# Scores of a Taylor attention as pairs of 64-row tiles over two heads, in place of 128-row tiles over four

## The chip, the cores and the metric

One Trainium2 chip, all 8 of its cores. Each core runs the same program and writes 512 of the 4096 output tokens. The metric is the device time in microseconds of the slowest core. Engines: PE (TensorE), DVE (VectorE), ACT (ScalarE), POOL (GpSimd), SP (SyncE, which issues DMAs).

## What is computed

Two layers on x of 4096 tokens by 256. The change is in the first block, a causal linear attention with 16 heads, 16 features and 64 values per head:

```python
qf, kf = taylor_exp(q), taylor_exp(k)     # 1, x/2, x x^T / (4 sqrt 2)
for each chunk of 128 tokens:             # S, z: running sums over the chunks before
    attn = einsum('bhid,bhjd->bhij', qi, ki) * mask
    num = einsum('bhij,bhje->bhie', attn, vi) + einsum('bhid,bhde->bhie', qi, S)
    den = attn.sum(-1) + einsum('bhid,bhd->bhi', qi, z)
    yi = num / (den + EPS)
    S, z = S + kf^T v, z + sum kf
x = x + y @ Wo.T
```

Inside a chunk the product of the features is 1 + s + s*s/2 with s = q.k/4, which is half of (s + 1)^2 + 1; the kernel computes (s + 1)^2 + 1. After this come an FFN with blockwise FP4 rounding, a state-space block, softmax attention and a mixture of experts; none of them is changed.

## The kernel before

The stages run one after the other. `taylor_attention` is the first, and every core computes the whole of it: all 32 tiles of 128 tokens. Inside a stage each engine has its own list of instructions in a fixed order, tied together by semaphores.

The order is `TURN`, a list written out by hand: an item is a kind of work, a lag in tiles and a part. One turn does the outputs (`out`, two halves of 8 heads) and the joins to the state (`jn`, three parts) of tile i, the scores (`sc`, two halves) and the turned second-order features (`a`) of tile i + 1, the transposed keys and queries (`bk`, `bq`) of tile i + 2, and the projections (`xT`, `qk`, `v`) of tile i + 3, and it projects the tile before (`p`). PE works through the whole list, ACT through the copies that go with it. DVE has a list of its own, `STEPS`. Products that PE makes pass through a ring of three PSUM banks; `READ` says which semaphore frees an item's bank, and the item three places later waits for it.

Matrix products are made in three parts, with each operand split in a high part and a rest (`Halves`, `multiply`, L101 to L103); products with few columns use four 32-column matmuls (`multiply_by_columns`, L110).

The transposed queries and keys, `bq` and `bk`, stand as 128 rows by 512: 4 groups of 4 heads, each head with 32 rows (16 features, then rows that serve other products), and 128 tokens per group. For the scores, ACT copies the keys with a scale from column 2 of `count`, which is 1 on feature rows and 0 on the others, into `kbT.high` (L523), and DVE makes `kbT.rest` from the same PSUM bank (L363). The queries are laid out block-diagonally in `qbT_own`: for each group four blocks of 128 tokens, and block i holds head i's 32 rows; everything else is zero, which POOL writes once at the start (L308). Filling it takes ACT four copies of 32 rows (L517), behind a copy of everything to `qbT` (L513), and DVE four subtractions of 32 rows (L356), each of which waits for its copy. `scores` then multiplies a group's 128 rows of keys with 512 columns: four heads' scores at once in one PSUM bank, two groups a half.

ACT squares the two banks into `pk` (L538), DVE adds 1 and applies the causal mask (L398), and `outputs` uses 128 columns of `pk` per head as weights. PE's instructions around the scores: the first half stands behind the transposes of y (L676) and ahead of those of xn (L579); the second between two groups of transposes of `qa` (L613). The bank of the transposes of xn is freed by the first of two operations of L369 (`rest_of_y`). The bank of `bq` passes to the first transposes of y (L676).

In the FFN, the last of six pieces of the inner dimension of 704 has 64 rows. In softmax attention, scores (L2048) and maxima (L2038) are made by two matmuls on rows 0 to 49 and 64 to 113 (or 0 to 47 and 64 to 111), which write different PSUM banks.

Of the kernel before, what the change touches and what calls it, by code (L numbers as in the profile page):

```python
# [5 lines left out]
F32 = mybir.dt.float32  # L6
# [3 lines left out]
ALU = mybir.AluOpType  # L10
ACT = mybir.ActivationFunctionType
# [175 lines left out]
def taylor_attention(nc, g, a, quantized):  # L187
# [20 lines left out]
    UNITS = H + NG  # L208
    JOINS = [(0, 7), (7, 14), (14, UNITS)]
# [8 lines left out]
    with Scope(nc, "tay") as st:  # L218
        wqk, wv = Halves(st, "wqk", [P, KD, 2 * D]), Halves(st, "wv", [P, KD, V0])
        wo = Halves(st, "wo", [P, KY, D])  # L220
        count = st.sb("count", [P, 3])
# [9 lines left out]
        qbT_own = Halves(st, "qbT_own", [P, NG, G, P])  # L231
# [15 lines left out]
        q_part = st.sem("q_part")  # L247
        const_done = st.sem("const_done")
        NCONST = 3 + 3 + 2 + 2 + 2 + 2
# [10 lines left out]
        READ = {"xT": (x_rest, 1), "qk": (qk_moved, 1), "v": (v_moved, NV), "bq": (q_moved, 1), "bk": (k_rest, 1),  # L260
# [36 lines left out]
        def make_constants(pool):  # L297
# [9 lines left out]
            for t in (qbT_own.high, qbT_own.rest):  # L307
                done(pool.memset(t[:, :, :, :].bitcast(F32), 0.0))  # L308
# [10 lines left out]
        with nc.Block() as block:  # L319
# [14 lines left out]
            def _(dve):  # L334
# [17 lines left out]
                def rest_of_queries(n):  # L352
                    for i in range(G):
                        dve.wait_ge(*((q_part, n * (G - 1) + i + 1) if i < G - 1 else (q_moved, n + 1)))
                        r = slice(i * W, i * W + W)
                        last = dve.tensor_tensor(qbT_own.rest[r, :, i, :], qbT[n % 2][r, :, :],  # L356
                                                 qbT_own.high[r, :, i, :].bitcast(F32), ALU.subtract)
                    last.then_inc(q_rest, 1)
# [117 lines left out]
            def _(act):  # L476
# [29 lines left out]
                def turned_queries(n):  # L506
# [8 lines left out]
                    for i in range(G):  # L515
                        r = slice(i * W, i * W + W)
                        act.activation(qbT_own.high[r, :, i, :], new[r, :, :], ACT.Copy  # L517
                                       ).then_inc(q_part if i < G - 1 else q_moved, 1)
# [47 lines left out]
            def _(pe):  # L566
# [49 lines left out]
                def scores(n, half):  # L616
# [5 lines left out]
                    for b in range(2):  # L622
                        j = 2 * half + b
                        last = multiply(pe, sc[:, b, :], kbT.at(slice(None), j),
                                        [t.rearrange("p i t -> p (i t)") for t in qbT_own.at(slice(None), j)],
                                        True, True)
                    last.then_inc(sc_ready, 1)

                def outputs(n, half):
# [6 lines left out]
                    for s, b, h, to in heads:  # L636
                        last = multiply_by_columns(pe, to, pk[:, half, b, s * P:s * P + P],
# [1856 lines left out]
def feature_counts():  # L2494
# [4 lines left out]
    return np.stack([a, b, linear], axis=1)  # L2499
# [16 lines left out]
```

## Time and profile before

| | us |
|---|---|
| runs of the kernel before | 1941.46, 1956.97, 1961.76 (median 1956.97) |
| profiled execution, its time | 1964.3 |
| span of its slowest core (core 1) | 1962.6 |
| spans of the other cores | 1924.1 to 1954.8 |
| PE busy over the span | 1726.5 (88%) |
| DVE busy | 1564.6 (80%) |
| ACT busy | 900.6 (46%) |
| POOL busy | 400.2 (20%) |

The time is that of the whole execution; the span runs from the first to the last instruction of one core. Busy shares are averages over stages with different limits. A matmul's duration contains the way through the array, so matmuls overlap in the records: the pace of a group is read from the starts, not from durations. The first stage ends at about 797 us.

### The profile page before, as it was taken

What the parts mean: (1) busy time and instruction counts of PE and PEld (TensorE: products, weight loads), DVE (VectorE), ACT (ScalarE), POOL (GpSimd) and SP (SyncE); (2) the same over time, 40 slices, a digit from 0 to 9 for tenths busy, and PEclk for the clock granted to TensorE, in tenths of its full rate; (3) what the DMA queues carried; (4) which work ended last, traced back from release to release, by engine and by line L of the source; (5) the groups of instructions that cost most, each with busy time, mean ns of one, the idle gap of its engine ahead of it and who ended that gap; (6) DMA issues with size and microseconds to landing.
All of it is one profiled execution on the core that took longest, in us unless ns stands there. A gap on an engine that the chain in (4) does not pass through costs nothing. (4 is left out here: it accounts for less than half of the span.)

```text
span 1962.6 us, 54465 instructions; the slowest of 8 cores (1924.1 to 1962.6 us)
## 1 busy us (share of the span) xinstructions
PE 1726.5 (88%) x23708; PEld 1276.9 (65%) x23708; DVE 1564.6 (80%) x2557; ACT 900.6 (46%) x1402; POOL 400.2 (20%) x354
## 2 busy tenths in 40 slices
PE   6999999999999999677878889998584999999977
PEld 4777787888787877577777777776571333333433
DVE  6988888888887877699999848778576579999927
ACT  5444444444444442323222265453461467777761
POOL 2000000000000000378787615342200000000000
PEclk9999999999999999789999999998795579999988
DMA  4000000000000000300000000000046122223000
GB/s 142 3 3 14 13 13 14 17 13 16 13 6 3 3 3 4 92 1 1 1 1 1 1 20 1 0 1 1 22 172 145 21 42 42 42 49 55 2 2 11
DMA packets 33085, 49.22 MB, mean 25 GB/s; under 512 B 6712, under 2 KB 24768, under 8 KB 31296
## 3 DMA queue, kind: packets, MB, share of 16 engines
q1 hardware_dynamic: 32560, 44.85, 9.6%
q8 instruction: 189, 3.10, 0.7%
q10 hardware_dynamic: 288, 0.89, 0.2%
q14 instruction: 48, 0.39, 0.1%
HBM read 33.13 MB, written 12.32 MB: 23 GB/s over the span
## 5 line engine op out<-in xcount | busy, mean ns | idle before, releaser
L1984 DVE TENSOR_REDUCE soft_pm<-soft_ring 128x1 f32<-128x1024 f32 x256 | 310.4, 1222 | 64.6 <-PE soft_ring L2038 62.4
L1973 ACT ACTIVATE soft_pk<-soft_ring 128x1024 f32<-128x1024 f32 x256 | 260.2, 1025 | 145.4 <-PE soft_ring L2048 145.2
L538 ACT ACTIVATE tay_pk<-tay_sc 128x1024 f32<-128x1024 f32 x64 | 65.7, 1026 | 270.7 <-PE tay_ob L110 269.0
L2074 PE MATMUL soft_acc<-soft_pk,x_V 128*32 128x256 f32 x2048 | 175.6, 423 | 2.1 <-ACT soft_pk L1973 0.9
L530 ACT ACTIVATE tay_qaT<-tay_ring 128x512 f32<-128x512 f32 x128 | 74.7, 601 | 104.2 <-PE tay_ring L613 104.2
L101 PE MATMUL ffn_y<-f_wdT_high,ffn_hqT_high 128*128 128x256 f32 x192 | 67.4, 351 | 47.7 <-DVE ffn_hqT_rest L1028 47.1
L2048 PE MATMUL soft_ring<-soft_q,soft_k 50*128 50x512 f32 x384 | 101.7, 527 | 0.7
L356 DVE TENSOR_TENSOR tay_qbT_own_rest<-tay_qbT,tay_qbT_own_high 32x512 fp32r<-32x512 f32 x128 | 87.4, 683 | 17.4 <-ACT tay_qbT_own_high L517 16.1
L2038 PE MATMUL soft_ring<-soft_k,soft_q 48*128 48x512 f32 x384 | 95.8, 498 | 5.8 <-ACT soft_pk L1973 4.2
L746 POOL TENSOR_TENSOR tay_piece<-tay_piece,tay_inv 128x256 f32<-128x256 f32 (+1 forms) x18 | 11.0, 610 | 421.2 <-DVE tay_inv L742 421.2
L2074 PEld LDWEIGHTS soft_acc<-soft_pk,x_V 128*32 128x32 f32 x2048 | 43.6, 112 | 81.5 <-issue 70.8
L110 PE MATMUL tay_jn<-tay_vt,tay_ka 128*32 128x65 f32 x3968 | 79.3, 222 | 16.9 <-issue 7.0
L2048 PEld LDWEIGHTS soft_ring<-soft_q,soft_k 50*128 50x128 f32 x384 | 37.9, 194 | 85.8 <-issue 56.1
L110 PEld LDWEIGHTS tay_jn<-tay_vt,tay_ka 128*32 128x32 f32 x3968 | 66.6, 110 | 34.2 <-issue 24.9
L2217 POOL MEMSET moe_before<- 128x64 f32 x1 | 0.2, 151 | 425.2 <-POOLq L2104 425.2
L1098 ACT ACTIVATE ffn_hqT_high<-ffn_h 128x512 fp32r<-128x512 f32 x32 | 19.1, 598 | 143.8 <-PE ffn_h L1150 143.8
L613 PE MATMUL tay_ring<-all_ident,tay_qa 128*128 128x128 f32 x512 | 81.3, 281 | 1.0 <-DVE tay_qa L391 0.4
L101 PEld LDWEIGHTS ffn_y<-f_wdT_high,ffn_hqT_high 128*128 128x128 f32 x192 | 41.7, 217 | 59.5 <-DVE ffn_hqT_rest L1028 53.5
L110 PE MATMUL tay_ob<-tay_S,tay_qaT 128*32 128x65 f32 x3968 | 70.4, 220 | 10.4 <-issue 10.4
L1585 POOL TENSOR_TENSOR ssm_yT_rest<-ssm_y,ssm_yT_high 128x512 fp32r<-128x512 f32 x32 | 51.9, 1646 | 131.9 <-ACT ssm_yT_high L1421 131.9
L398 DVE SCALAR_TENSOR_TENSOR tay_pk<-tay_pk,tay_mask 128x1024 f32<-128x1024 f32 x64 | 77.8, 1216 | 0.0
L101 PE MATMUL tay_ring<-tay_wo_high,tay_yT_high 128*128 128x256 f32 x256 | 75.5, 295 | 1.7 <-DVE tay_yT_rest L369 1.5
(462 smaller groups left out, 5198.2 us busy)
## 6 DMA issues: line engine op xcount, KB each, us to landing
soft_k<-k SPq DMA_DIRECT2D x72, 128.0 KB, 4.0
k<-pj_parts SPq DMA_DIRECT2D x16, 512.0 KB, 3.2
x_X<-in_x SPq DMA_DIRECT2D x3, 1024.0 KB, 15.7
soft_q<-q SPq DMA_DIRECT2D x93, 32.0 KB, 3.7
quantized<-tay_piece SPq DMA_DIRECT2D x18, 128.0 KB, 1.7
ffn_quant<-quantized SPq DMA_DIRECT2D x6, 384.0 KB, 5.5
x_k<-k SPq DMA_DIRECT2D x18, 128.0 KB, 3.9
x_we<-in_We SPq DMA_DIRECT2D x2, 1024.0 KB
```

Of the source, the lines that this page charges most:

```text
L101: pe.matmul(out, a_high, b_high, start=start, stop=False)
L110: last = pe.matmul(out[c:c + Q], lhsT[:, c:c + Q], rhs, start=start, stop=stop, skip_group_check=True)
L356: last = dve.tensor_tensor(qbT_own.rest[r, :, i, :], qbT[n % 2][r, :, :], qbT_own.high[r, :, i, :].bitcast(F32), ALU.subtract)
L398: dve.scalar_tensor_tensor(p, p, 1.0, mask[:, :].unsqueeze(1).to_broadcast([P, HALF, P]), ALU.add, ALU.mult).then_inc(masked, 1)
L530: act.activation(qaT[n % 2][:, part * G:part * G + G, :], ring[:, BANK["a", n, part], :].rearrange("p (j t) -> p j t", t=P), ACT.Copy).the ...
L538: act.activation(pk[:, half, :, :], sc[:, :, :], ACT.Square, bias=1.0).then_inc(squared, 1)
L613: last = pe.transpose(to[:, j * P:j * P + P], qa[:, part * G + j, :], g.ident[:, :])
L1973: act.activation(pk[:, t % 2, 2 * half:2 * half + 2, :], ring[:, SLOT["sc", t, half], :, :], ACT.Exp).then_inc(exp_done, 1)
L1984: dve.tensor_reduce(pm[h % 2][:, qt, kb:kb + 1], ring[:, SLOT["max", h, qt, kb], :, :], axis=AX.XY, op=ALU.max).then_inc(max_done, 1)
L2038: last = pe.matmul(to[:, r, :], qst[i][rows, qt * P:qt * P + P], kst[i][rows, kb * BLK:kb * BLK + BLK], start=True, stop=True)
L2048: last = pe.matmul(to[:, r, :], kst[h % SLOTS][rows, key:key + P], qst[h % SLOTS][rows, :], start=True, stop=True)
L2074: last = pe.matmul(acc[CG * j:CG * j + CG, QUERIES[part]], g.V[:, tile, h, :], pk[:, t % 2, j, QUERIES[part]], start=s == 0 and part == 0, ...
```

## The change

`qbT_own` becomes half as wide: for each group of four heads two blocks instead of four. Block i holds the heads i and i + 2 of the group, so rows 0 to 63 and rows 64 to 127 each contain a block-diagonal pair of heads. Each half of the rows is a tile of its own: per group and part of the product there are two matmuls of 64 rows and 256 columns, which write different banks of `sc`. Matmuls of the scores: 12 a half instead of 6, with as many weight loads.

The blocks are filled by operations on all 128 rows: ACT copies PSUM times column 3 + i of `count`, and DVE multiplies PSUM by the same column and subtracts. The two new columns are 1 on the feature rows of the heads of block i and 0 elsewhere, so no zeros need to stand there first: the two memsets of POOL are left out. The signals of the first three copies are gone; the bank of `bq` is freed by `q_rest`, DVE's signal, instead of `q_moved`, ACT's. `pk` holds the heads in another order, which `weights_of` follows.

```diff
+    ROW_TILES, HALF_ROWS, PAIR = 2, 64, 2
+    PAIR_MASK = 3
-        count = st.sb("count", [P, 3])
+        count = st.sb("count", [P, 3 + PAIR])
-        qbT_own = Halves(st, "qbT_own", [P, NG, G, P])
+        qbT_own = Halves(st, "qbT_own", [P, NG, PAIR, P])
-        NCONST = 3 + 3 + 2 + 2 + 2 + 2
+        NCONST = 3 + 3 + 2 + 2 + 2
-        READ = {"xT": (x_rest, 1), "qk": (qk_moved, 1), "v": (v_moved, NV), "bq": (q_moved, 1), "bk": (k_rest, 1),
+        READ = {"xT": (x_rest, 1), "qk": (qk_moved, 1), "v": (v_moved, NV), "bq": (q_rest, 1), "bk": (k_rest, 1),
...
-            for t in (qbT_own.high, qbT_own.rest):
-                done(pool.memset(t[:, :, :, :].bitcast(F32), 0.0))
...
                 def rest_of_queries(n):
-                    for i in range(G):
-                        dve.wait_ge(*((q_part, n * (G - 1) + i + 1) if i < G - 1 else (q_moved, n + 1)))
-                        r = slice(i * W, i * W + W)
-                        last = dve.tensor_tensor(qbT_own.rest[r, :, i, :], qbT[n % 2][r, :, :],
-                                                 qbT_own.high[r, :, i, :].bitcast(F32), ALU.subtract)
+                    new = ring[:, BANK["bq", n, 0], :].rearrange("p (j t) -> p j t", t=P)
+                    dve.wait_ge(q_moved, n + 1)
+                    for i in range(PAIR):
+                        last = dve.scalar_tensor_tensor(qbT_own.rest[:, :, i, :], new,
+                                                        count[:, PAIR_MASK + i:PAIR_MASK + i + 1],
+                                                        qbT_own.high[:, :, i, :].bitcast(F32), ALU.mult, ALU.subtract)
                     last.then_inc(q_rest, 1)
...
-                    for i in range(G):
-                        r = slice(i * W, i * W + W)
-                        act.activation(qbT_own.high[r, :, i, :], new[r, :, :], ACT.Copy
-                                       ).then_inc(q_part if i < G - 1 else q_moved, 1)
+                    for i in range(PAIR):
+                        last = act.activation(qbT_own.high[:, :, i, :], new, ACT.Copy,
+                                              scale=count[:, PAIR_MASK + i:PAIR_MASK + i + 1])
+                    last.then_inc(q_moved, 1)
...
                         j = 2 * half + b
-                        last = multiply(pe, sc[:, b, :], kbT.at(slice(None), j),
-                                        [t.rearrange("p i t -> p (i t)") for t in qbT_own.at(slice(None), j)],
-                                        True, True)
+                        for part, (keys, queries) in enumerate(((kbT.high, qbT_own.high), (kbT.high, qbT_own.rest),
+                                                                (kbT.rest, qbT_own.high))):
+                            for r in range(ROW_TILES):
+                                rows = slice(r * HALF_ROWS, (r + 1) * HALF_ROWS)
+                                last = pe.matmul(sc[:, r, b * PAIR * P:(b + 1) * PAIR * P], keys[rows, j, :],
+                                                 queries[rows, j, :, :].rearrange("p i t -> p (i t)"),
+                                                 start=part == 0, stop=part == 2, skip_group_check=True)
                     last.then_inc(sc_ready, 1)
+
+                def weights_of(half, h):
+                    b, r, i = h % HALF // G, h % G // PAIR, h % PAIR
+                    first = (b * PAIR + i) * P
+                    return pk[:, half, r, first:first + P]
...
-                        last = multiply_by_columns(pe, to, pk[:, half, b, s * P:s * P + P],
+                        last = multiply_by_columns(pe, to, weights_of(half, h),
                                                    columns(vt[n % 3], h), s == 0, n == 0)
...
-    return np.stack([a, b, linear], axis=1)
+    pair = [linear * (np.arange(P) // 32 % 2 == i) for i in range(2)]
+    return np.stack([a, b, linear, *pair], axis=1).astype(np.float32)
```

## Rows read from the trace of the kernel before

**Rows 1.** Busy time by stretch, steady first stage: stretch, length, engines, clock, DMA

```profile
90.00:742.00 652.00, 625.47 (x14632) 521.84 (x14631) 546.51 (x914) 289.44 (x515) 34.87 (x54) 1.00 0.04 10
```

**Rows 2.** The same view for two successive turns: PE, PEld, DVE, ACT, POOL

```profile
355.32:378.30 22.98, 22.66 (x538) 19.12 (x537) 20.31 (x36) 10.67 (x19) 1.98 (x3) 1.00 0.05 14
378.30:402.18 23.88, 23.28 (x539) 19.23 (x537) 20.39 (x36) 10.69 (x19) 1.98 (x3) 1.00 0.04 11
```

**Rows 3.** Timeline of PE, first half of the scores: start, duration, instruction

```profile
376.67 0.60 PE L676 MATMUL tay_ring<-all_ident,tay_y 128*128 128x128 f32 x4
377.02 0.48 PE L101 MATMUL tay_sc<-tay_qbT_own_high,tay_kbT_high 128*128 128x512 f32 x1
...
378.27 0.40 PE L103 MATMUL tay_sc<-tay_qbT_own_high,tay_kbT_rest 128*128 128x512 f32 x1
378.51 0.38 PE L579 MATMUL tay_ring<-all_ident,tay_xn 128*128 128x128 f32 x2
```

**Rows 4.** Line L579, 90 to 742 us: weight loads, and whom PE waited for

```profile
L579 PEld LDWEIGHTS tay_ring<-all_ident,tay_xn x54: 137/139/148, 89.9 to 714.2; 128*128 128x128 f32 x54
...
  DVE tay_yT_rest L369: 6.0, 15
```

**Rows 5.** Waits, 90 to 742 us: who <- whom, us in total, times, longest

```profile
PE tay_ob L110 <- issue: 13.7, 11, 1.8
```

**Rows 6.** Timeline of PE in softmax attention: at 2.4 GHz, and at 1.2 GHz

```profile
1601.05 0.51 PE L2048 MATMUL soft_ring<-soft_q,soft_k 50*128 50x512 f32 x2
1601.39 0.40 PE L2038 MATMUL soft_ring<-x_k,soft_q 48*128 48x512 f32 x2
```

```profile
1478.95 1.65 PE L2038 MATMUL soft_ring<-x_k,soft_q 48*128 48x512 f32 x6 [11.80 <-DMA soft_q<-q]
```

**Rows 7.** Timeline of PE in the FFN, around the piece of 64 rows

```profile
883.04 0.28 PE L103 MATMUL ffn_y<-f_wdT_high,ffn_hqT_rest 128*128 128x256 f32 x1
883.25 0.39 PE L101 MATMUL ffn_y<-f_wdT_high,ffn_hqT_high 64*128 64x256 f32 x1
883.48 0.28 PE L102 MATMUL ffn_y<-f_wdT_rest,ffn_hqT_high 64*128 64x256 f32 x1
883.60 0.27 PE L103 MATMUL ffn_y<-f_wdT_high,ffn_hqT_rest 64*128 64x256 f32 x1
883.80 0.76 PE L1150 MATMUL ffn_h<-all_ident,ffn_hq 128*128 128x128 f32 x5
```

**Rows 8.** Timeline of PE: transposes behind the scores, and behind a join

```profile
364.43 0.60 PE L613 MATMUL tay_ring<-all_ident,tay_qa 128*128 128x128 f32 x4
...
368.61 0.66 PE L613 MATMUL tay_ring<-all_ident,tay_qa 128*128 128x128 f32 x4
```

**Rows 9.** Timeline of ACT, keys and queries

```profile
369.88 0.70 ACT L523 ACTIVATE tay_kbT_high<-tay_ring,tay_count 128x512 fp32r<-128x512 f32 x1
370.45 0.62 ACT L530 ACTIVATE tay_qaT<-tay_ring 128x512 f32<-128x512 f32 x1
...
371.41 2.42 ACT L517 ACTIVATE tay_qbT_own_high<-tay_ring 32x512 fp32r<-32x512 f32 x4
```

**Rows 10.** Timeline of DVE, keys, queries and turned y (in brackets: idle before, releaser)

```profile
370.81 0.74 DVE L363 SCALAR_TENSOR_TENSOR tay_kbT_rest<-tay_ring,tay_count,tay_kbT_high 128x512 fp32r<-128x512 f32 x1
372.02 2.77 DVE L356 TENSOR_TENSOR tay_qbT_own_rest<-tay_qbT,tay_qbT_own_high 32x512 fp32r<-32x512 f32 x4 [0.47 <-ACT tay_qbT_own_high L517]
...
377.56 1.29 DVE L369 TENSOR_TENSOR tay_yT_rest<-tay_ring,tay_yT_high 128x512 fp32r<-128x512 f32 x2
```

**Rows 11.** Timeline of PE: the first transposes of y

```profile
374.83 0.60 PE L676 MATMUL tay_ring<-all_ident,tay_y 128*128 128x128 f32 x4
```

**Rows 12.** Timeline of POOL: the last of its constants

```profile
12.00 0.29 POOL L311 TENSOR_SCALAR_AFFINE_SELECT tay_mask<-tay_mask 128x128 f32<-128x128 f32 x1
```

**Rows 13.** Busy time by stretch, start of softmax attention: core 0, then core 1

```profile
1464.00:1587.00 123.00, 92.10 (x778) 36.91 (x778) 94.50 (x95) 57.49 (x58) 2.72 (x6) 0.78 0.46 88
...
1464.00:1587.00 123.00, 93.27 (x489) 33.82 (x487) 71.89 (x73) 38.94 (x40) 2.71 (x6) 0.53 0.40 88
```

More of the change, by code:

```diff
@@ L246, in taylor_attention @@
         x_rest, q_rest, k_rest, y_rest = (st.sem(n + "_rest") for n in ("x", "q", "k", "y"))
-        q_part = st.sem("q_part")
         const_done = st.sem("const_done")
-        NCONST = 3 + 3 + 2 + 2 + 2 + 2
+        NCONST = 3 + 3 + 2 + 2 + 2
         xn_done, lin_done, qa_done, ka_done, masked, y_done, s_done, x_done, den_done = (st.sem(n) for n in (
```

## The prediction

> **What bounds the kernel now.** I read the busy time by stretch first. In the steady part of the first stage, 652 us long, TensorE is busy for 625 us with its clock fully granted, VectorE for 547 and ScalarE for 289 [rows 1]. Two turns (one token tile each) follow: 22.98 us and 23.88 us, nearly the same work in both, and PE busy for all but 0.3 and 0.6 us [rows 2]. So TensorE's stream of instructions sets the pace, and what shortens it counts 32 times. Next I read the timeline of the shorter turn. A half of the scores, six 128-row matmuls of 512 columns, runs from 377.02 to 378.51, where the transposes of xn start: 1.49 us, 0.23 to 0.24 us a matmul [rows 3]. VectorE is the other thing to see: the bank of these transposes is released by the first of two operations of L369, which ends at 377.56 + 0.69 = 378.25 (0.69 us each, the second starts 0.60 behind the first) [rows 10], and the transposes' weight load comes at 378.30, where the next turn begins [rows 2]. The two engines arrive there abreast, and in 15 places PE is the one that waits, 6.0 us in all with its loads [rows 4]. A gain on PE ahead of L579 is therefore worth something only if VectorE's chain up to L369 shortens too.
>
> The average turn is (714.2 - 89.9) / 26 = 24.0 us [rows 4], 1.0 more than the shortest. That 1.0 us is stops in the long runs of 32-column matmuls at L110. They are put down to "issue": in the outputs alone 11 of them with 13.7 us in the steady part, the longest 1.8 [rows 5]; those in the joins come on top. No buffer is waited for there; I take them for the supply of instructions.
>
> **The scores on PE.** Per half it was 6 matmuls of 512 columns; it is 12 of 256 on 64 rows, in 6 pairs. The trace holds no pair of 256 columns, but both halves of the question. In softmax attention, pairs of 48 or 50 rows in either half of the array with 512 columns take 0.51 us from first start to last end [rows 6], hardly more than the 0.48 us of one alone [rows 3]: pairs run side by side. In the FFN the last piece has 64 rows and 256 columns: inside it a matmul follows at 0.12 us, weight load hidden [rows 7]. So I take 0.12 us for a pair. That piece also shows what it costs to go from 128 rows to 64 and back: entry 0.21 instead of 0.12 us (+0.09), the next start 0.23 instead of 0.12, as the second load is not hidden (+0.11), exit 0.20 instead of 0.12 (+0.08), and a group of four transposes after a change of form takes 0.66 instead of 0.60 us [rows 7, 8] (+0.06). Per half, from the last transpose ahead of it (377.00, as four start 0.11 apart) to an undisturbed transpose behind it, before: 0.02 + 1.49 = 1.51. After: 0.20 to the first pair, 0.23 to the second, 4 x 0.12 to the sixth, 0.20 to the transposes, 0.06 in them: 1.17. That saves 0.34 us of the 0.7 us that halving the columns alone would give; the rest goes into four changes of form a turn that are not there today, since transposes stand on both sides of both halves. Bounds: 0.69 saved if changes of form were free, 0.38 lost if pairs don't run side by side (12 x 0.12 in place of 6).
>
> The Trainium skill's page "TensorEngine Tiling (Array Packing)", section Key Properties, says that changing the tiling mode drains the engine; its table of speedups gives up to 2x for a contraction of 64. By the table alone the saving would be 0.7 us a half, 45 us in all, 1912; the rows above, with the drain in them, halve it.
>
> **ScalarE and VectorE for the queries.** ScalarE: four copies on 32 rows, 2.42 us from 371.41, become two of full height with a scale from count. That is L523's form: 0.70 us, and the next operation starts 0.57 after it [rows 9]. Done at 371.41 + 0.57 + 0.70 = 372.68, at most 372.81. VectorE: four subtractions, 372.02 + 2.77 = 374.79, become two of L363's form, 0.74 us each [rows 10]. But it no longer starts behind ScalarE's first copy: the one signal comes after both. Start 372.7 to 372.8, end 374.1 to 374.3. So VectorE does 1.3 us less work and ends 0.45 to 0.7 us earlier; the rest turns into waiting for ScalarE. I take 0.6. What follows (add_state, last_products, L369) moves up by as much, since the joins, qk and turned y that it needs are done by then.
>
> Added wait: the ring's bank of the turned queries is now free at VectorE's end, not ScalarE's. The next on it is yT's first part on PE, at 374.83 [rows 11]. With q_rest at 374.1 to 374.3 it does not wait, by 0.5 us; behind it are v, yT, the scores. In turns with a stop in jn ahead of it the cover is thinner, at most 0.1 us a turn lost.
>
> **The sum of a turn.** Second half of the scores (between jn and out): PE alone sets it, -0.34. First half (ahead of L579): PE -0.34, VectorE -0.45 to -0.7, so -0.34 where both were abreast, and up to -0.6 where PE waited for L369. Shortest turn 22.98 - 0.68 = 22.3. Over the 26 measured turns: 26 x 0.68 = 17.7. In 15 of them, with the wait at L579 [rows 4], 0.2 more each, 3.0. In the 11 with a stop in the outputs right behind L579 [rows 5] I expect its end to be tied to when PE's queue got past L579, which is VectorE's time: 0.2 more, 2.2. The six further tiles at either end 0.6 each, 3.6. Against that, a turn has 24 PE instructions more (12 loads, 12 matmuls) on 1,075 [rows 2]; at 1.0 us of stops a turn this adds 0.02 each, 0.7 in all. Sum 17.7 + 3.0 + 2.2 + 3.6 - 0.7 = 26 us.
>
> At nothing: the two memsets left out on POOL, since POOL's constants end at 12.29 [rows 12] and the waits for them stand behind the splitting of the weights (L343); the DMA of count, 20 bytes a row instead of 12; masking, squaring and the outputs' loads keep their shapes and only read other columns of pk. The later stages are untouched.
>
> The profiled execution is 1964.3 us (its span 1962.6), so 1938 by it; the median of the runs shown is 1956.97, 7 less, so 1931. One thing blurs this. Softmax attention begins at the lower clock, 1.2 GHz, for a time that differs by core: 0.53 granted on core 1 and 0.78 on core 0 over the same 123 us [rows 13], and these two end 34 us apart. This is outside the change and moves the slowest core by 10 us either way. A measurement of this kernel tells about 1% (20 us) from no change.
>
> **Rivals.**
> A. The stops take the gain. Faster scores bring PE sooner to the runs at L110; if the next instructions come at a time of their own, what the second half saves is stood out there. For it: 1.0 us a turn already goes there [rows 4, 5]. Against it: the second half stands ahead of 288 matmuls and loads of the outputs in which, in the turns shown, PE runs through [rows 2]. Half the gain left: -13 us, 1944.
> B. Loads of the pairs aren't hidden. Two consecutive pairs stand 0.34 apart in attention, for 0.23 of columns [rows 6]. Pitch 0.23 in place of 0.12: 0.20 + 5 x 0.23 + 0.20 + 0.06 = 1.61 against 1.51, so +0.1 a half on PE; with VectorE's shorter chain about +4 us, 1961. Against it: three pairs at the lower clock take 1.65 us [rows 6], where unhidden loads would need some 1.8, and those 0.34 hold a wait for another engine. The Trainium skill's page "TensorE: Matmul & The Clock Gate", section The mechanism, bears on this one: it lets a load overlap running matmuls of other row groups, or go to the background buffer. If only the first were so, B would hold.
> C, slower: pairs of these matmuls don't run side by side, as both read columns at 256 a time and alternate loads between them. Then a half is 0.38 longer, a turn 0.76, 32 turns +24 us: 1981. It decides as soon as a pair takes over 0.19 us (0.57 + 5 x 0.19 = 1.52 a half). Against it: attention's pairs of 512 columns, which alternate loads in the same way, don't do so [rows 6].
>
> **Chances.** Forecast 0.68 (own range 1918 to 1943), A 0.17, B 0.10, C 0.05. The time is the forecast's, 1931. The range goes from 1914 (changes of form cheaper, a luckier attention) to 1950 (A and an unlucky attention), which leaves out B, C and little else. Faster by over 1% (under 1937): most of the forecast, 0.66. Within 1%: the rest of it, A, B, 0.29. Slower: 0.05.
>
> **What would show it.** On PE, a half of the scores as 12 matmuls in 6 pairs 0.12 apart, and 1.15 us, not 1.49, from the first to the next transposes; L613 behind it at 0.66. ScalarE's two copies at 0.70, VectorE's two at 0.74 with 1.1 to 1.3 us of waiting ahead of them, 0.47 today [rows 10]. Shortest turn 22.3, mean 23.1 to 23.2. The stage ends 26 us sooner, the other stages last as long. Wrong if pairs are 0.2 apart, if L676 waits for VectorE, or if "issue" at L110 grows by over 0.3 us a turn.

## The result, and the profile after

The changed kernel takes 1922.22 us (median of 4 runs, 1914.31 to 1929.97) against 1959.37 us for the kernel before (4 runs beside them, 1941.46 to 1972.38): a ratio of 0.9856, 95% interval 0.9808 to 0.9904. The forecast was 1931 in a range of 1914 to 1950. The profiled execution took 1924.64 us. In some executions of any of these kernels the cores of one die show a lower granted clock and take longer; ratios here compare the others alone, so this one is not the quotient of the two medians (0.981).

The view of the cores shows how far one execution's span is from a clean measure:

```profile
core: us from the first to the last instruction, mean granted TensorE clock
...
core 1: 1899.1 us, clock 0.952
core 2: 1922.9 us, clock 0.938
```

The two do the same work and end 24 us apart. What differs is the time that TensorE spends at 1.2 GHz in the stages behind the first: 176 us on core 1, 238 on core 2, as in the kernel before [rows 13]. In the first stage it is 0 to 7 us on every core, and 3 to 10 in the kernel before. So I compare kernels by the first stage: the time from its first to its last matmul, as a mean over the eight cores of the profiled execution. Before it is 777.1 us (772.9 to 780.0), after 749.1 (747.1 to 751.4), so 28.0 us less. The rest of the span is 1149.3 us before and 1143.7 after, as means over cores that differ by 31 and by 28 us among themselves; I read nothing from that difference.

Busy time by stretch, core 2: the steady part, then the shortest turn.

```profile
90.00:710.00 620.00, 595.62 (x14743) 499.56 (x14745) 501.22 (x852) 260.11 (x458) 34.85 (x54) 1.00 0.04 10
382.00:404.33 22.33, 22.01 (x552) 18.44 (x550) 19.01 (x34) 9.63 (x18) 1.98 (x3) 1.00 0.05 15
```

The shortest turn is 22.33 us in place of 22.98 [rows 2]. PE is still busy for all but 0.3 us of it. VectorE lost 1.3 us (20.31 to 19.01) and ScalarE 1.0, but they don't set the length. PE's timeline of the first half of the scores, up to the outputs:

```profile
405.57 0.39 PE L103 MATMUL tay_ring<-tay_wv_high,tay_xnT_rest 128*128 128x512 f32 x1
405.80 0.60 PE L685 MATMUL tay_ring<-all_ident,tay_y 128*128 128x128 f32 x4
406.33 0.39 PE L628 MATMUL tay_sc<-tay_qbT_own_high,tay_kbT_high 64*128 64x256 f32 x2
406.55 0.28 PE L628 MATMUL tay_sc<-tay_qbT_own_rest,tay_kbT_high 64*128 64x256 f32 x2
406.67 0.28 PE L628 MATMUL tay_sc<-tay_qbT_own_high,tay_kbT_rest 64*128 64x256 f32 x2
406.79 0.28 PE L628 MATMUL tay_sc<-tay_qbT_own_high,tay_kbT_high 64*128 64x256 f32 x2
406.91 0.28 PE L628 MATMUL tay_sc<-tay_qbT_own_rest,tay_kbT_high 64*128 64x256 f32 x2
407.03 0.28 PE L628 MATMUL tay_sc<-tay_qbT_own_high,tay_kbT_rest 64*128 64x256 f32 x2
407.24 0.44 PE L579 MATMUL tay_ring<-all_ident,tay_xn 128*128 128x128 f32 x2
```

Six pairs stand where six matmuls stood: 0.91 us from the first to L579, in place of 1.49 [rows 3]. The second pair comes 0.22 behind the first, the four others 0.12 apart, L579 0.21 behind the last, each as the sum had it. What VectorE does for the queries and for L369 (start, duration, instruction, idle time before it):

```profile
400.00 0.74 DVE L363 SCALAR_TENSOR_TENSOR tay_kbT_rest<-tay_ring,tay_count,tay_kbT_high 128x512 fp32r<-128x512 f32 x1
401.94 1.41 DVE L355 SCALAR_TENSOR_TENSOR tay_qbT_own_rest<-tay_ring,tay_count,tay_qbT_own_high 128x512 fp32r<-128x512 f32 x2 [1.20 <-ACT tay_qbT_own_high L516]
403.27 0.34 DVE L431 SCALAR_TENSOR_TENSOR tay_S<-tay_jn,tay_count,tay_S 128x130 f32<-128x130 f32 x1
403.53 1.98 DVE L431 SCALAR_TENSOR_TENSOR tay_SB<-tay_jn,tay_count,tay_SB 32x260 f32<-32x260 f32 x4
405.54 0.43 DVE L382 TENSOR_TENSOR tay_lin<-tay_lin 128x256 f32<-128x256 f32 x1
405.99 0.69 DVE L369 TENSOR_TENSOR tay_yT_rest<-tay_ring,tay_yT_high 128x512 fp32r<-128x512 f32 x1
407.12 0.69 DVE L369 TENSOR_TENSOR tay_yT_rest<-tay_ring,tay_yT_high 128x512 fp32r<-128x512 f32 x1 [0.43 <-ACT tay_yT_high L545]
```

L355 waits 1.20 us for both of ScalarE's copies, where its predecessor waited 0.47 for one [rows 10]. From the start of L363 to the end of the queries' rest it is 3.35 us now and was 3.98 [rows 10], so 0.63 less. The first L369 ends at 406.68, 0.56 ahead of L579. The bank of the turned queries, now freed by q_rest, holds nothing up: q_rest comes at 403.35, and L685, which needs it, starts at 403.97 without a wait:

```profile
403.97 0.60 PE L685 MATMUL tay_ring<-all_ident,tay_y 128*128 128x128 f32 x4
```

Line L579 from 90 to 710 us, its weight loads and whom PE waited for, and then all of PE's waits there (who, for whom, us in total, times, longest):

```profile
L579 PEld LDWEIGHTS tay_ring<-all_ident,tay_xn x52: 137/140/143, 107.6 to 684.3; 128*128 128x128 f32 x52
...
its engine sat idle before it (us, times) until:
who waited for it (us, times):
```

```profile
PE tay_ob L110 <- issue: 12.4, 11, 1.6
PE tay_jn L110 <- DVE tay_S L431: 5.7, 15, 0.8
PE tay_jn L110 <- issue: 5.1, 10, 0.8
```

Nothing stands behind "until": the 15 waits at L579 [rows 4] are gone. From 107.6 to 684.3 it is 25 turns of 23.07 us, against 24.0 before. The stops in the outputs are there as before (12.4 us, [rows 5]: 13.7). And one wait catches the eye that the prediction never named, for VectorE's adding of the state (L431), 5.7 us; it is no work of the change, as the kernel before has 5.2 us of it on the same core in the same stretch.

### The profile page after: what moved, and what is told of

It is laid out like the page before. It is cut to its first block and busy times, and to the rows that moved or that the text cites. A ratio compares the mean times of both kernels' runs of the same rounds, so it can differ in the third digit from the quotient of the medians.

```text
span 1922.9 us, 55102 instructions; the slowest of 8 cores (1899.1 to 1922.9 us)
## 1 busy us (share of the span) xinstructions
PE 1685.0 (88%) x24092; PEld 1248.2 (65%) x24092; DVE 1522.0 (79%) x2493; ACT 867.4 (45%) x1338; POOL 396.9 (21%) x352
## 5 line engine op out<-in xcount | busy, mean ns | idle before, releaser
L110 PE MATMUL tay_jn<-tay_vt,tay_ka 128*32 128x65 f32 x3968 | 79.7, 221 | 16.1 <-DVE tay_S L431 6.1
L110 PEld LDWEIGHTS tay_jn<-tay_vt,tay_ka 128*32 128x32 f32 x3968 | 67.2, 110 | 33.0 <-issue 24.4
L613 PE MATMUL tay_ring<-all_ident,tay_qa 128*128 128x128 f32 x512 | 83.1, 285 | 0.7 <-issue 0.6
L110 PE MATMUL tay_ob<-tay_S,tay_qaT 128*32 128x65 f32 x3968 | 71.5, 220 | 11.4 <-issue 11.2
L355 DVE SCALAR_TENSOR_TENSOR tay_qbT_own_rest<-tay_ring,tay_count,tay_qbT_own_high 128x512 fp32r<-128x512 f32 x64 | 45.1, 747 | 38.2 <-ACT tay_qbT_own_high L516 38.2
```

The source lines that it names most:

```text
L110: last = pe.matmul(out[c:c + Q], lhsT[:, c:c + Q], rhs, start=start, stop=stop, skip_group_check=True)
L613: last = pe.transpose(to[:, j * P:j * P + P], qa[:, part * G + j, :], g.ident[:, :])
```

## The experiments

For each kernel I took the same figures from its profiled execution, all as means over the eight cores. A turn runs from one L579 to the next; "slack" is the time from the end of the first L369 to the start of L579; the wait at L579 is the time from the start of the matmul ahead of it to its own, over what that takes where nothing is waited for (0.23 us behind 128-row matmuls of 512 columns, 0.12 in e3, 0.21 in the others); a stop is a gap of over 0.5 us between two matmuls of the outputs (tay_ob, L110), summed from 90 us to the last turn. The runs were made on several chips, one profiled execution each.

```
kernel                        first   shortest  mean   slack at  wait at  stops in
                              stage   turn      turn   L579      L579     tay_ob
before                        777.1   22.97     23.95  0.16       2.5     15.0
b1_before_products_later      769.6   22.97     23.69  0.52       0.0     11.9
e2_half_the_filling           757.0   22.97     23.33  1.41       0.0      2.4
e1_fill_by_rows               761.4   22.58     23.42  0.06      10.6     12.8
changed                       749.1   22.31     23.05  0.42       0.0     12.9
changed, once more (r1)       747.3   22.31     23.02  0.43       0.0     11.8
e5_tile_after_tile            747.7   22.32     23.00  0.43       0.0     11.4
e4_one_row_tile               783.1   23.72     24.12  1.12       0.0      4.7
e3_whole_rows                 734.8   21.63     22.62  0.21       2.1     15.1
v4_products_later             743.6   22.31     22.85  0.87       0.0      7.3
v1_state_first                739.9   21.97     22.78  0.22       0.0     11.9
v5_state_and_products         735.5   21.97     22.63  0.67       0.0      7.3
v6_scores_before_outputs_too  731.6   21.82     22.51  0.73       0.0      7.7
```

**The changed kernel once more.**

> The changed kernel once more, as it is, to see how far the numbers of the first stage repeat on another chip or another day: shortest turn 22.31 us to 0.02, mean turn 23.05 to 0.1, first stage 749 to 3, all as means over the eight cores; the stages after it within 20 us.

It repeats: the shortest turn to 0.01 us, the mean turn to 0.03, the stage to 2 us, the stops in the outputs to 1.1. What differs by clearly more than that in the table is read as real; one repetition is a thin measure of it. Of the whole kernel's three times here, 1918.72 to 1965.4 us, the profiled one is 1918.72, inside the 1914.31 to 1929.97 of the first measurement.

**The scores without the new filling.**

> The changed kernel with the old filling: eight operations of 32 rows instead of four of the whole height; the scores stay pairs of 64-row tiles. My theory (two parts that are joined: shorter scores free PE, and the shorter filling keeps VectorE from taking the freed time back): the filling is as long as before, so the first half of the scores still finds VectorE's copy at the same moment of VectorE's chain (7.3 us from the first outputs' copy to the end of q's rest, where the change made it 6.65) while PE arrives 0.3 us earlier: L579 waits for VectorE in most turns, and about 0.3 us a turn of the gain is gone: turns of 23.3 to 23.5 us, the kernel 8 to 14 us slower than the changed one, 1931 to 1937, that is 0.985 to 0.993 of the kernel before. Rival A (the scores alone did it, the filling is hidden under PE wherever it is): no wait at L579 for VectorE, turns of 23.05 us, and the same time as the changed kernel, 0.9856 of before. Rival B (the filling did it, the scores gave nothing): the time of before.

```
                     for i in range(G):
                         r = slice(i * W, i * W + W)
                         act.activation(qbT_own.high[r, :, i % PAIR, :], new[r, :, :], ACT.Copy
...
                         last = dve.tensor_tensor(qbT_own.rest[r, :, i % PAIR, :], qbT[n % 2][r, :, :],
                                                  qbT_own.high[r, :, i % PAIR, :].bitcast(F32), ALU.subtract)
```

The ratio is 0.9924 of before (0.9876 to 0.9971), and the first stage is 12.3 us longer than in the changed kernel. The waits of PE from 90 to 690 us, core 3:

```profile
PE tay_ob L110 <- issue: 9.6, 9, 1.5
PE tay_ring L581 <- DVE tay_yT_rest L371: 8.0, 23, 0.6
```

L581 is L579 here. It waits in nearly every turn, as my theory had it; the shortest turn is 22.58, so of the 0.66 us that the change takes off it, 0.39 are left. The scores alone are worth 15.7 us of the stage, with the filling 28.0. Rival A, that the filling is hidden wherever it is, falls, and so does rival B, that the scores gave nothing.

**The filling without the scores.**

> The kernel before with its scores over four heads, but only heads 0 and 1 of each group of four are copied in and have their rest taken (four operations of 32 rows a turn instead of eight); the queries of the two other heads stay zero, so their scores are left out of the computation while PE's instructions all stay. My theory: PE bounds the turn, so the shorter filling only takes the 15 waits at L579 for VectorE (6.0 us in all over the stage, some of them in the shadow of a later wait): 3 to 6 us faster than the kernel before, shortest turn unchanged at 23.0 us. Rival B (the filling bounded the turn): the shortest turn falls by 0.5 us or more, and the kernel is 15 us or more faster.

```
...
-                    for i in range(G):
+                    for i in range(2):
                         r = slice(i * W, i * W + W)
                         act.activation(qbT_own.high[r, :, i, :], new[r, :, :], ACT.Copy
-                                       ).then_inc(q_part if i < G - 1 else q_moved, 1)
+                                       ).then_inc(q_part if i < 1 else q_moved, 1)
```

This kernel leaves out the scores of two heads in four; PE's instructions all stay. Both theories missed. The shortest turn stays, 22.97, so PE bounds it as I said. But the stage is 20.1 us shorter, not 3 to 6, and the ratio 0.9887 (0.9833 to 0.994). The waits of PE from 90 to 690 us, core 0:

```profile
PE tay_jn L110 <- DVE tay_S L431: 5.8, 16, 1.1
PE tay_jn L110 <- issue: 5.7, 10, 0.9
PE tay_ob L110 <- issue: 2.0, 4, 0.7
```

The stops in the outputs are 4 with 2.0 us; in the kernel before it is 10 with 11.9 on the same core and stretch. PE's program is the same, instruction for instruction. So the waits at L579, 2.5 us, are not the whole of what VectorE's lateness costs: the stops behind it hang on it too. It is not the filling of the change: this one is done 1.25 us sooner (slack 1.41 in place of 0.16), that of the change about 0.6. No run has the change's filling with the old scores. The next two runs were made to separate this from other things that a shorter filling changes.

**Only the order of VectorE's work.**

> The kernel before, unchanged in its scores and in its filling, with one edit in VectorE's order: the last products (0.43 us, L382) go between the two copies of yT's rest in place of ahead of both, so that the first copy, which L579 waits for, is done 0.4 us earlier. My theory now (formed on the runs with the old filling and with half of it): a wait at L579 costs twice, once itself, and once because PE's queue, held at that wait, doesn't run ahead to ask for its next instructions, so that the 32-column matmuls of the outputs run dry behind it, 1.2 to 2 us each time. Then this edit does what half of the filling did without touching the filling: the waits at L579 go (3.3 us of a stage), and the stops in the outputs fall from 15 us to under 6: mean turn 23.3 to 23.5 us against 23.95, shortest turn unchanged at 22.97, the first stage 14 to 20 us shorter, the kernel 0.989 to 0.993 of before. Rival A (the stops come from how full VectorE and ScalarE are, or from how many instructions they fetch, and not from the wait): the waits go, 3 us are gained, the stops in the outputs stay at 13 to 15 us. Rival B (the stops are where a boundary of 256 instructions happens to fall): the same as rival A.

> The same edit of VectorE's order in the changed kernel. There L579 has no wait left, but yT's rest is done only 0.6 us ahead of it; with the edit it is 1.0 us ahead. My theory (how far PE's queue can run ahead at L579 sets the stops in the outputs): the stops in the outputs, 12.9 us of a stage, fall to 2 to 6, mean turn 22.65 to 22.8 us against 23.05, shortest turn unchanged at 22.3, 7 to 11 us faster than the changed kernel. Rival (only a wait that PE itself feels brings stops): no change, turns of 23.05 us.

```
-                         (add_state, 0, (2,)), (last_products, 3, ()), (rest_of_y, 0, (0,)),
-                         (rest_of_y, 0, (1,))]
+                         (add_state, 0, (2,)), (rest_of_y, 0, (0,)), (last_products, 3, ()),
+                         (rest_of_y, 0, (1,))]
```

In both kernels VectorE does the same operations, and PE's program is untouched; the first L369 comes 0.4 us sooner and L382 later. In the kernel before the stage fell by 7.5 us: half of what I expected, more than rival A's 3. The ratio of the whole, 0.9955 (0.9899 to 1.0011), does not tell it from no change. The waits went, 2.5 us, and the stops lost 3.1, to 11.9, where under 6 was expected. In the changed kernel, where there is no wait at L579 to take away, the stops fell from 12.9 to 7.3 (expected: 2 to 6), the mean turn to 22.85 (22.65 to 22.8) and the stage by 5.5 us (7 to 11): the right way, and less than expected each time; its rival, no change, falls. The whole kernel's times scatter here (1912.42 to 1994.5 us, 4 runs) and give no ratio, so this one rests on the first stage. There the clock was as in the other kernels (1.2 GHz for 3 to 10 us), also on core 2, whose span is 1940.0 us for 289 us at 1.2 GHz in the later stages. PE's waits from 90 to 690 us, core 2 of v4:

```profile
PE tay_ob L110 <- issue: 7.4, 11, 1.2
PE tay_jn L110 <- issue: 5.6, 10, 0.9
```

Set in the order of their slack, 0.06 to 0.22 us of slack go with 11.9 to 15.1 us of stops, 0.42 to 0.52 with 11.4 to 12.9, 0.67 to 0.87 with 7.3 to 7.7, 1.12 with 4.7, 1.41 with 2.4. From half a microsecond on the stops fall with the slack; below that slack alone doesn't tell them apart (v1 has 11.9 and e3 15.1 us at the same 0.2). That is where my expectation for b1 went wrong: with 0.52 of slack it could not do what e2 did with 1.41. e4 (below) fits in although it makes PE slower and leaves VectorE's work alone, so less work on VectorE is not needed for fewer stops.

The packets of the queue that brings PE's instructions (q8; PE issues 256 instructions from one packet to the next, on average) tell how. In the kernel before and in e2, with the same program, I counted the instructions that PE had issued when each packet started, on core 0. For most of the 35 packets between 187 and 377 us the two agree within 40; packets 33, 37 and 50 start 140, 166 and 114 instructions later in the kernel before. Behind just these three it has stops in the outputs, which end at 234.8, 259.4 and 331.0 us; e2 has none behind 33 and 37, and behind 50 one of 0.69 us in place of 1.46. And in all of the 262 stops of this kind in before, changed, e2 and v4, PE goes on 2.2 to 2.9 us (median 2.5) after the last packet began. The outputs use 128 instructions in 0.94 us, so 2.5 us are 340 of them, over a packet's worth. My reading, which no run shows directly: a queue that has been held at L579 asks late, and the outputs run dry. How far it reads ahead, and by what it is held when PE itself doesn't wait, these counts don't show. The stops in the joins (6.6 to 8.1 us in every kernel) don't follow this slack and stay unexplained.

**The two prices on PE: forms, and running side by side.**

> The changed kernel, but from tile 1 of the tokens on each pair of 64-row matmuls is one matmul over all 128 rows and 256 columns: it adds two heads' scores of different halves into one bank and leaves the second bank unwritten. It holds half the columns of a pair taken in turn, and no change of the tile's form. My theory: a change of form costs at entry (0.09 us over the pitch and 0.11 of a load that nothing hides) and at exit (0.08 us), so without it a half of the scores takes 0.3 to 0.35 us less, the turn 0.6 to 0.7 us less: shortest turn 21.6 to 21.8 us if PE still bounds it, 15 to 19 us faster than the changed kernel; and if VectorE's chain takes over, waits at L579 appear and less than that is gained. Rival (the form costs nothing beyond what a load always costs): the three matmuls at 0.117 us each are as long as the three pairs, and the turn stays at 22.3 us.

> The changed kernel with both matmuls of each pair on rows 0 to 63 (the second repeats the first head pair's product and leaves the heads of rows 64 to 127 out of the scores), so that the two cannot run side by side; instructions and columns are those of the changed kernel. My theory (the gain comes from two tiles that run at the same time): six matmuls of 256 columns one behind the other, 0.107 us and a load each, in place of three pitches of 0.117: a half takes 0.4 to 0.7 us more, the turn 0.8 to 1.4 us, shortest turn 23.1 to 23.7, the kernel 22 to 38 us slower than the changed one, 1944 to 1960. Rival (the gain is only that of fewer instructions, 24 instead of 32 a turn or so, and not of running side by side): the turn stays near 22.3 and the time near 1922.

```
e3:  for r in range(ROW_TILES if n == 0 else 1):
         rows = slice(r * HALF_ROWS, (r + 1) * HALF_ROWS) if n == 0 else slice(0, P)
e4:  for r in range(ROW_TILES):
         rows = slice(0, HALF_ROWS)
```

e3, timeline of PE, core 6: the last transposes, the first and the last of the six matmuls, and what follows.

```profile
402.36 0.60 PE L685 MATMUL tay_ring<-all_ident,tay_y 128*128 128x128 f32 x4
402.71 0.36 PE L628 MATMUL tay_sc<-tay_qbT_own_high,tay_kbT_high 128*128 128x256 f32 x1
402.91 0.28 PE L628 MATMUL tay_sc<-tay_qbT_own_rest,tay_kbT_high 128*128 128x256 f32 x1
...
403.38 0.28 PE L628 MATMUL tay_sc<-tay_qbT_own_high,tay_kbT_rest 128*128 128x256 f32 x1
403.70 0.44 PE L579 MATMUL tay_ring<-all_ident,tay_xn 128*128 128x128 f32 x2
```

Without a change of form the first score starts 0.35 us behind the first transpose, with it 0.53 (406.33 - 405.80): entry costs 0.18. The turn is 21.63, 0.68 us less, which is 0.34 a half, all as expected (21.6 to 21.8). But L579 is now up against VectorE: in the turn shown it comes 0.32 us behind the last matmul, where 0.12 is its pace without a wait, and over the stage it waits 2.1 us. The slack is halved, and the stops are 15.1 us in place of 12.9. The mean turn gains only 0.43, the stage 14.3 where 15 to 19 was expected. So a gain on PE is partly handed back, in waits for certain; that the stops rise through the slack is not shown, since v1 has as little slack and 11.9 us of them. This kernel is wrong in its scores: it adds those of two heads.

The Trainium skill's page "TensorEngine Tiling (Array Packing)", section Key Properties, says that changing the tiling mode drains the engine; the 0.34 us a half is what two such changes came to here.

e4, the same timeline, core 2:

```profile
386.87 0.66 PE L613 MATMUL tay_ring<-all_ident,tay_qa 128*128 128x128 f32 x4
387.45 0.50 PE L628 MATMUL tay_sc<-tay_qbT_own_high,tay_kbT_high 64*128 64x256 f32 x2
387.79 0.39 PE L628 MATMUL tay_sc<-tay_qbT_own_rest,tay_kbT_high 64*128 64x256 f32 x2
...
388.74 0.40 PE L628 MATMUL tay_sc<-tay_qbT_own_high,tay_kbT_rest 64*128 64x256 f32 x2
389.07 0.66 PE L613 MATMUL tay_ring<-all_ident,tay_qa 128*128 128x128 f32 x4
```

Two matmuls on the same rows take 0.24 us, a pair on different rows 0.12. A half is 1.62 us, against 0.91, the shortest turn 23.72 (expected: 23.1 to 23.7), and the stage 34.0 us longer than in the changed kernel (22 to 38) and 6 longer than in the kernel before. That is rival C of the prediction made real: running side by side is what pays for the change. The loads are hidden here too (0.12 us a matmul, of which 256 columns at 2.4 GHz are 0.107), so an unhidden load, rival B, isn't what separates the two kernels. This kernel leaves out the scores of half the heads.

**The order of the two tiles.**

> The changed kernel with the three matmuls of one 64-row tile in a row, then the three of the other (the tile outside, the parts inside), so that neighbours in PE's queue use the same rows except once in three. My theory (two tiles run side by side only if the matmul that follows is on the other rows): of the five borders inside a product one allows it instead of three, a half takes 0.2 to 0.5 us more, shortest turn 22.7 to 23.3 us against 22.31. Rival (PE looks further ahead than one instruction): the turn stays at 22.31.

```
-                        for part, (keys, queries) in enumerate(...):
-                            for r in range(ROW_TILES):
...
+                        for r in range(ROW_TILES):
...
+                            for part, (keys, queries) in enumerate(...):
...
```

```profile
383.87 0.39 PE L628 MATMUL tay_sc<-tay_qbT_own_high,tay_kbT_high 64*128 64x256 f32 x2
384.09 0.29 PE L628 MATMUL tay_sc<-tay_qbT_own_rest,tay_kbT_high 64*128 64x256 f32 x2
384.21 0.28 PE L628 MATMUL tay_sc<-tay_qbT_own_high,tay_kbT_rest 64*128 64x256 f32 x2
```

My theory falls. On core 4 (above) the program issues three matmuls of one tile, then three of the other, and the timeline, which is in order of start, shows them in pairs all the same, 0.12 us apart. The turn is 22.32 us.

**Where the next wait was.**

> The changed kernel with another edit of VectorE's order: the second part of the state is added ahead of the second mask, so that the third run of state matmuls (tay_jn) doesn't wait for L431. My theory: the wait of 0.32 to 0.39 us a turn goes, and by the same rule part of the stops in tay_jn (7.8 us of a stage): mean turn 22.5 to 22.75, shortest turn 21.9 to 22.0, 8 to 14 us faster than the changed kernel. Rival A: what is taken from this wait comes back at L579 or at a later wait for VectorE: no change. Rival B: only the wait goes, the stops in tay_jn stay: mean turn 22.7.

> Both edits of VectorE's order in the changed kernel. My theory: their gains add up, mean turn 22.1 to 22.4 us against 23.05, the first stage 18 to 26 us shorter than that of the changed kernel, the kernel 0.973 to 0.978 of before. Rival (VectorE's chain from the first outputs to yT's rest is the bound by then, and takes the freed time back): waits at L579 of 0.2 us or more a turn, mean turn 22.5 or more.

> The changed kernel with both edits of VectorE's order, and in PE's order the second half of the scores after the transposes of a's second part, so that the outputs follow it: between transposes on one side only, one change of the tile's form a turn less, if the outputs' 32-column tiles are another form anyway. My theory (a change of form costs 0.08 to 0.1 us over the pitch, and the first weight load behind it 0.11): shortest turn 21.75 to 21.9 us against 21.97, mean turn 22.4 to 22.6, the first stage 2 to 6 us shorter than with VectorE's two edits alone, the kernel 0.971 to 0.976 of before. Rival (the exit into 32-column matmuls costs as much as the exit into transposes): shortest turn 21.97 as before it.

```
-                         (keep_causal, 1, (1,)), (add_state, 0, (1,)), (rest_of_keys, 2, ()), (rest_of_queries, 2, ()),
+                         (add_state, 0, (1,)), (keep_causal, 1, (1,)), (rest_of_keys, 2, ()), (rest_of_queries, 2, ()),
v6 as well:
-         ... ("jn", 0, 0), ("a", 1, 0), ("sc", 1, 1), ("a", 1, 1), ("out", 0, 1), ...
+         ... ("jn", 0, 0), ("a", 1, 0), ("a", 1, 1), ("sc", 1, 1), ("out", 0, 1), ...
```

v1 starts from this row of the changed kernel (core 2), in which a run of joins stands behind VectorE:

```profile
400.24 0.44 PE L110 MATMUL tay_jn<-tay_vt,tay_ka 128*32 128x65 f32 x16 [0.32 <-DVE tay_S L431]
```

With the state added ahead of the mask the shortest turn falls to 21.97, the stage by 9.2 us. PE's waits from 90 to 690 us, core 2 of v1:

```profile
PE tay_ob L110 <- issue: 11.2, 12, 1.4
PE tay_jn L110 <- issue: 5.1, 10, 1.0
...
PE tay_ring L101 <- DVE tay_kbT_rest L363: 0.9, 3, 0.4
```

The wait for L431 is gone, the stops are not, and the mean turn is 22.78, so rival B of that run was nearer (22.7). Both orders together (v5) give 735.5 us, 13.6 less than the changed kernel, about the sum of the two alone (9.2 and 5.5), where 18 to 26 was hoped for, and a ratio to before of 0.9737 (0.9649 to 0.9825). The mean turn, 22.63, is where that run's rival had it (22.5 or more), but the waits at L579 that the rival wanted did not come. v6 puts the scores between transposes and outputs and saves one change of form a turn: shortest turn 21.82, within the expected 21.75 to 21.9. Its ratio to before is 0.9734 (0.9674 to 0.9794), and its profiled execution, 1910.28 us, is below all four of the changed kernel. That it beats v5 rests on the first stage alone (731.6 against 735.5 us).

## Why the prediction came out, point by point

**PE bounds the turn, VectorE stands abreast at L579: right.** e2 leaves the shortest turn at 22.97, so it is PE's. e1 shows that without the shorter filling L579 waits in nearly every turn and 12.3 of the 28.0 us are gone. What the change's filling is worth without the new scores was not measured; e2's 20.1 us come from a filling that ends 0.6 us sooner still.

**Price of the pairs: right as a sum, with two of its parts booked wrongly.** 0.23, four times 0.12 and 0.20 were forecast, 0.22, 0.12 and 0.21 measured; transposes behind a change take 0.66 (e4's row of L613). The shortest turn was to be 22.3 and is 22.31. The bounds were measured as well: free changes of form save 0.34 a half more (e3, bound 0.35), and pairs that don't run side by side cost 0.71 a half (e4). But the prediction put 0.11 us, the unhidden second load, to the change of form, and said that before a matmul took 0.23 to 0.24 throughout. In e3, without a change of form, the second matmul still comes 0.20 behind the first (402.91 - 402.71), and in the kernel before 0.32:

```profile
377.34 0.40 PE L102 MATMUL tay_sc<-tay_qbT_own_rest,tay_kbT_high 128*128 128x512 f32 x1
```

So some 0.08 us of it is paid without a change of form too. What the two changes of form add is 0.18 at the entry (forecast: 0.09), 0.02 at the second load (0.11), 0.08 to 0.09 at the exit (0.08) and 0.06 in the transposes (0.06): 0.34 us, as forecast. The two errors cancel, since the row of the FFN from which they were read holds both effects. The list of what would show the step had a slip: it gave 1.15 us from the first pair to the next transposes, where its own terms add to 0.91, which is what stands in the timeline.

**ScalarE and VectorE: right.** 0.45 to 0.7 us sooner, 0.6 taken, 0.63 measured; the wait ahead of L355 is 1.20 (1.1 to 1.3 forecast). L685 doesn't wait for q_rest.

**The sum: 26 us forecast, 28.0 measured in the first stage.** The part of the shortest turn is 26 x 0.66 = 17.2, for 17.7. What goes beyond it, 26 x (0.90 - 0.66) = 6.2, was put at 3.0 + 2.2 - 0.7 = 4.5, which was too small. By the table the wait at L579 gave 2.5 of it (forecast: 3.0) and the stops in the outputs 2.1 (2.2, and 3.2 by r1); 1.6 are left, which I can't place, and the 0.7 to be lost is not to be seen. Another 4.6 are left for the tiles at the ends, for 3.6. That the stops would not grow with 24 more instructions a turn held; the rule behind it, an end tied to when the queue gets past L579, points the right way, but the lever was far larger than I saw. With 1.4 us of slack 12.6 of the 15.0 us of stops go (e2). The change itself raised the slack only from 0.16 to 0.42, since PE took most of what VectorE gained, and below half a microsecond the stops hardly follow the slack.

**Rival A**, that the stops take the gain: false for this change (15.0 to 12.9 us), though in e3 they rose by 2.2. **B and C**: the pairs are 0.12 apart. e4 shows what C would have been: on PE 0.75 us a turn over the kernel before (22.97 to 23.72; 0.76 was worked out), but only 0.17 in the mean turn and 6 us in the stage, where I had 24, because the later PE gives VectorE 1.12 us of slack, and the wait at L579 and 10.3 us of stops go. C was priced without that.

**The step to 1931.** By the ratio the change takes 28.2 us off the 1956.97 (19 to 38 by its interval), which is 1928.8 and agrees with the first stage's 28.0. The median of the four runs, 1922.22, lies 6.6 below that, within what the later stages move from core to core; I can't resolve that part.

## What to carry over

An engine that is 0.1 us early at a wait and one that is 1 us early look the same in a list of waits, but not in time: where long runs of short instructions follow, the slack at the last wait ahead of them went with how long they ran dry, once it was over half a microsecond. Look for it as the distance between the releaser's end and the waiter's start, not as idle time; and first try the free move, another order on the engine that releases. When two engines arrive abreast, shorten both, and price each alone. Two tiles of 64 rows pay where neighbours have the same form, and less by 0.17 us for every change between forms.

## What the chip showed that I had not expected

Stops of 0.5 to 2 us in the 32-column matmuls of the outputs end 2.2 to 2.9 us after a packet of PE's instructions starts, in all 262 of them; they shrink from 15.0 to 2.4 us a stage as the slack at the wait ahead goes from 0.16 to 1.41, with PE's program unchanged.

The two row tiles run as two streams. In the changed kernel, where they alternate in the program, partners start about 3 ns apart; in e5, where the second tile's three matmuls stand behind the first's three, about 10 ns apart, and the turn is the same to 0.01 us. So two more matmuls of the first tile and their loads are looked past before the second tile's first. The Trainium skill's page "TensorE: Matmul & The Clock Gate", section The mechanism, names a reorder window of 64, within which loads for other rows are pulled ahead; as to the loads e5 agrees. The same section of the Trainium skill says of matmuls that they start and end strictly in the program's order. There e5 differs, and the measurement decides: the second tile's first matmul starts 10 ns behind the first tile's first, ahead of two matmuls that the program has before it. The same section of the Trainium skill says of loads that they overlap running matmuls only when their rows differ, in its list of what overlaps. e4 does not agree: on the same 64 rows, a load and 256 columns come every 0.12 us.
